# A two-layer expert network with attention: down products in array halves, slots given out by groups of tokens

## The edit

- Slots are given out group by group (4 tiles, 512 tokens) with running counts by expert: an expert gets a new tile when its last one is full. Rows of a group are scattered as soon as its slots are known. The steps are interleaved with the shared products on every engine.
- The zero fills are cut into three regions, and x comes in four parts instead of two. A fill moves 1056 floats a partition instead of 512.
- Slot 2p of a pair and slot 2p+1 are neighbours in HBM: partition p reads and writes 2 rows in one piece.
- The expert stage loads the two down weight blocks of a pair from HBM, 64 x 256 floats each, one into partitions 0 to 63 and one into 64 to 127. One transpose puts both h side by side, and each down product uses 64 rows of the array, with an output bank of its own. `hp` and its masks are gone; the copy of the transposed h moves from ScalarE to VectorE.
- SyncE loads rows and down weights in both layers; GpSimd stores layer 0's results.

```diff
 def route_and_shared(nc, mem, io, st, layer):
...
+        last_group = (0, NG // 2 - 1, NG - 1)
+        bounds = [0] + [E + GT * K * (g + 1) for g in last_group]
+        fills = [(b - a) * XW // ZERO for a, b in zip(bounds, bounds[1:])]
...
@@ sync
+                for r in range(3):
+                    if r == 1:
+                        load_x(2)
+                        load_x(3)
+                    rows = io.sorted_x[bounds[r] * P:bounds[r + 1] * P, :].rearrange("(p r) d -> p (r d)", p=P)
+                    for i in range(fills[r]):
+                        sp.dma_start(rows[:, i * ZERO:(i + 1) * ZERO], zeros).then_inc(zeros_out[r], 16)
@@ gpsimd
-            for k in range(K):
-                for t in range(NT):
-                    if t % (NT // 2) == 0:
-                        pool.wait_ge(rows_ready, 2 * k + t // (NT // 2) + 1)
...
+            for g in range(NG):
+                if first_layer and (g == 0 or g - 1 in last_group):
+                    r = last_group.index(g - 1) + 1 if g else 0
+                    pool.wait_ge(zeros_out[r], 16 * fills[r])
...
+                pool.wait_ge(rows_ready, g + 1)
+                for k in range(K):
+                    for t in range(g * GT, (g + 1) * GT):
+                        pool.indirect_dma_start(io.sorted_x[:, :], bass.IndirectOffsetOnAxis(ap=st.rows[:, k, t:t + 1], axis=0),
+                                                xn[:, t, :], None).then_inc(scattered, 16)
@@ vector, layer 0 (layer 1: choose and open_tiles one group ahead)
+                for g in range(NG):
+                    choose(g)
+                    gate(g, 0)
+                    if g:
+                        add_shared(g - 1, 0)
+                    if g + 1 < NG:
+                        normalise(g + 1)
+                    open_tiles(g)
+                    gate(g, 1)
+                    take_logits(g)
+                    if g:
+                        add_shared(g - 1, 1)
+                    place_tiles(g)
...
+                    gate(g, 2)
+                    take_rows(g)
+                    gate(g, 3)
+                    advance(g)
@@ tensor, layer 0
+                for g in range(NG):
+                    up(g, 0)
+                    if g:
+                        down(g - 1, 0)
+                    count(g)
+                    up(g, 1)
+                    if g:
+                        down(g - 1, 1)
+                    base(g)
+                    up(g, 2)
+                    planes(g)
+                    up(g, 3)
+                    if g + 1 < NG:
+                        flip_x(g + 1, 0)
+                        flip_x(g + 1, 1)
+                        logits_of(g + 1)
...
 def experts(nc, mem, io, st, layer):
...
+        dn = [m.sb(n + f"dn{i}", [P, D]) for i in range(4)]
-        hT = [m.sb(n + f"hT{i}", [P, 2, P]) for i in range(2)]
+        hT = [m.sb(n + f"hT{i}", [P, P]) for i in range(2)]
-        p_y = [m.ps(n + f"p_y{i}", [P, 2, D]) for i in range(2)]
+        p_h = [t[:, 2 * P:3 * P] for t in p_u]
+        p_y = [m.ps(n + f"p_y{i}", [P, 2, 512]) for i in range(2)]
-        src = io.sorted_x.rearrange("(i j p) d -> i p j d", j=2, p=P)
+        src = io.sorted_x.rearrange("(i p j) d -> p i j d", j=2, p=P)
...
@@ sync
+            def load_dn(p, q):
+                if not isinstance(p, int) or p >= 4:
+                    sp.wait_ge(down_done, p - 4 + 1)
+                _, at = nc.values_load_multi_w_load_instructions(
+                    st.where_dn[0:1, ds(2 * p, 2)], engines=(mybir.EngineType.SP,), min_val=0, max_val=(E - 1) * F,
+                    skip_runtime_bounds_check_because=held)
+                for j in range(2):
+                    sp.dma_start(dn[q][j * F:(j + 1) * F, :], io.tables["dn"][ds(at[j], F), :]).then_inc(dn_in[q], 16)
...
+            with sp.Fori(0, NPAIR // 4 - 2) as i:
+                for q in range(4):
+                    load_dn(4 * i + 4 + q, q)
+                    load_x(4 * i + 7 + q, (q + 3) % 4)
@@ gpsimd
+                else:
+                    pool.dma_start(slots_out[p, :, :, :], y[p % 4][:, :, :]).then_inc(y_out[p % 4], 16)
@@ tensor
                     pe.wait_ge(xT_copied, p + 3)
+                    wait(pe, hT_copied, p + 1)
...
-                    pe.wait_ge(hp_done, p + 3)
-                    for j in range(2):
-                        last = nc.tensor.transpose(p_h[b][:, j * P:(j + 1) * P],
-                                                   hp[b][:, j, :, :].rearrange("p a f -> p (a f)"), st.ident[:, :])
-                    last.then_inc(hT_done, 1)
+                    pe.wait_ge(h_done, p + 3)
+                    nc.tensor.transpose(p_h[b], h[b][:, :, :].rearrange("p j f -> p (j f)"), st.ident[:, :]).then_inc(hT_done, 1)
...
+                    pe.wait_ge(dn_in[q3], (p - q3) * 8 + 32)
                     wait(pe, y_ready, p - 1)
                     for j in range(2):
-                        last = nc.tensor.matmul(p_y[c2][:, j, :], hT[c2][:, j, :], st.dn[:, ds(at[2 + j], D)],
-                                                start=True, stop=True, skip_group_check=True)
+                        last = nc.tensor.matmul(p_y[c2][:, j, 0:D], hT[c2][j * F:(j + 1) * F, :], dn[q3][j * F:(j + 1) * F, :],
+                                                start=True, stop=True)
```

More of the change, by code:

```diff
@@ L136, in route_and_shared @@
         tot = spare_dn.take(NT)
[L137 to L141, removed]
+        total = spare_dn.take(1, rows=E)
+        fresh = spare_dn.take(1, rows=E)
+        fresh_b = spare_dn.take(2, BF16, rows=E)[:, 0:1]
+        opened_b = spare_dn.take(2, BF16, rows=E)[:, 0:1]
+        filled = spare_dn.take(1, rows=E)
+        tile1 = spare_dn.take(1, rows=E)
+        jump = spare_dn.take(1, rows=E)
+        step1 = spare_dn.take(1, rows=E)
+        end = spare_dn.take(1, rows=E)
+        junk = spare_dn.take(GT, rows=E)
+        filled_b = spare_dn.take(P, BF16, rows=E)
+        tile1_b = spare_dn.take(P, BF16, rows=E)
+        jump_b = spare_dn.take(P, BF16, rows=E)
         past = spare_dn.take(NX, BF16, rows=E)
+        passed = spare_dn.take(NX, I32)
         eid = spare_dn.take(NX)
-        eoff = spare_dn.take(NX)
         xn = m.sb(n + "xn", [P, NT, XW])
         hT = [m.sb(n + f"hT{i}", [P, HC, GT * P]) for i in range(2)]
-        lgT = [hT[1][:, i, :] for i in range(2)]
-        p_lg = [m.ps(n + f"p_lg{i}", [P, 512]) for i in range(NB)]
-        p_g, p_u = (p_lg[0], p_lg[2]), (p_lg[1], p_lg[3])
+        p_g = [m.ps(n + f"p_g{i}", [P, 512]) for i in range(2)]
+        p_u = [m.ps(n + f"p_u{i}", [P, 512]) for i in range(2)]
+        p_d = m.ps(n + "p_d", [P, 512])
         p_t = [m.ps(n + f"p_t{i}", [P, 512]) for i in range(2)]
[L153 to L157, removed]
+        p_r = m.ps(n + "p_r", [P, 512])
+        p_lg = p_r[:, 0:GE]
+        p_jump = p_r[:, GE:2 * GE]
+        p_rank = p_t[0][:, 0:GE]
+        p_tile = p_t[0][:, GE:2 * GE]
         if first_layer:
-            x_in = [m.sem(n + f"x_in{i}") for i in range(2)]
+            x_in = [m.sem(n + f"x_in{i}") for i in range(4)]
             consts_in = m.sem(n + "consts_in")
@@ L289, in _ @@
[L289 to L304, removed]
+                nc.vector.scalar_tensor_tensor(x2, p_d[:, :], 0.5, x2, ALU.mult, ALU.add).then_inc(added, 1)
@@ new lines, in normalise, with choose @@
+            def normalise(g):
+                if first_layer and g % 2 == 0:
+                    v.wait_ge(norm_link, 3 * (g // 2 + 1))
+                    v.wait_ge(rstd_ready, g // 2 + 1)
+                for t in range(g * GT, (g + 1) * GT):
+                    nc.vector.tensor_scalar(xn[:, t, 0:D], X[:, t * D:(t + 1) * D], st.mean[:, t:t + 1],
+                                            st.rstd[:, t:t + 1], ALU.subtract, ALU.mult).then_inc(xn_ready, 1)
+            def choose(g):
+                v.wait_ge(lg_copied, g + 1)
+                link(nc.vector.tensor_tensor(biased.rearrange("p (t e) -> p t e", e=E),
+                                             logits[:, g * GE:(g + 1) * GE].rearrange("p (t e) -> p t e", e=E),
+                                             st.bias[:, :].unsqueeze(1).broadcast_to([P, GT, E]), ALU.add))
+                for t in range(GT):
@@ L410, in _ @@
-            with v.Fori(0, (groups - 4) // 2) as i:
-                for par in range(2):
-                    shared_step(2 * i + 4 + par, par)
-            if late:
-                shared_step(groups - 1, (groups - 1) % 2)
+                links[0] += GT
+                v.wait_ge(chain, links[0])
+                at = top_at.rearrange("p (t j) -> p t j", j=8)
+                link(nc.vector.tensor_copy(top_f, at.rearrange("p t j -> p j t")[:, 0:K, :]))
+                for k in range(K):
+                    nc.vector.tensor_tensor(hot[:, k * GE:(k + 1) * GE].rearrange("p (t e) -> p t e", e=E),
+                                            st.iota_e[:, :].unsqueeze(1).broadcast_to([P, GT, E]),
```

(225 more changed lines are left out.)

513 lines of the change are left out of this document (173 added, 340 removed).

## The computation

```python
def ffn(x):                                   # x: 16 x 256 tokens of 256 -> n = 4096 tokens
    logits = flat @ router_w                  # 64 experts
    scores = softmax(logits)
    topk_idx = top_k(logits + router_bias, 4)
    topk_scores = scores[topk_idx] / scores[topk_idx].sum(-1)
    g = silu(flat @ wg[e]);  u = flat @ wu[e]         # 256 -> 64 for each expert e
    routed = sum(comb[n, e] * ((g * u) @ wd[e]))      # 64 -> 256
    shared = sum over 2 of (silu(flat @ swg) * (flat @ swu)) @ swd   # 256 -> 256 -> 256
    return routed + shared

x = x + 0.5 * ffn(layernorm(x))               # layer 0
x = x + attention(layernorm(x))               # 16 heads, 8 of keys and values, rotary, causal
x = x + 0.5 * ffn(layernorm(x))               # layer 1, the same weights
```

## The kernel as it stood

| | us |
|---|---|
| median of 3 runs (lowest, highest) | 1571.35 (1570.59, 1573.68) |
| the profiled execution | 1565.98 |
| its span in the trace | 1564.2 |
| TensorE busy in the span | 1259.0 |
| VectorE busy | 930.4 |
| ScalarE busy | 759.2 |
| GpSimd busy | 772.8 |

### Its profile

One profiled execution on the slowest core, in us unless ns is written; L12 is line 12 of the kernel. 1 busy time (PEld: TensorE's weight loads), 2 busy tenths in 40 slices (PEclk: granted clock), 3 DMA queues, 4 the chain that ended last, 5 costly groups with the idle time before them and its releaser, 6 DMA issues. The chain is left out here.

```text
span 1564.2 us, 28340 instructions
## 1 busy us (share of the span) xinstructions
PE 1259.0 (80%) x7751; PEld 877.6 (56%) x7807; DVE 930.4 (59%) x2645; ACT 759.2 (49%) x1474; POOL 772.8 (49%) x865
## 2 busy tenths in 40 slices
PE   1797995799999358988898898688896399999851
PEld 1353553799999234555554554335454399988721
DVE  5879211233333378999999995678711156555449
ACT  1310110477676139888898888320110166666500
POOL 2048776000000577677777641108877477777710
PEclk9989998899999679999999999889898699999965
DMA  9852753577777311111111100002293376766568
GB/s 356 337 196 73 312 198 124 173 221 221 220 220 223 127 44 48 35 47 34 47 34 47 34 1 1 1 11 87 97 377 143 113 215 215 214 210 209 166 226 331
DMA packets 137602, 234.07 MB, mean 150 GB/s; under 512 B 17616, under 2 KB 100176, under 8 KB 135888
## 3 DMA queue, kind: packets, MB, share of 16 engines
q1 hardware_dynamic: 103088, 150.76, 29.8%
q0 software_dynamic: 27648, 76.58, 14.1%
q10 hardware_dynamic: 6816, 6.12, 1.2%
HBM read 118.32 MB, written 115.08 MB: 149 GB/s over the span
## 5 line engine op out<-in xcount | busy, mean ns | idle before, releaser
L245 POOL DMA_INDIRECT sorted_x<-r_xn,rows x256 | 277.5, 1084 | 201.8 <-issue 83.4
L482 PE MATMUL r_p_lg<-up,sup 128*128 128x512 f32 (+1 forms) x480 | 223.6, 623 | 22.2 <-DVE r_hT L261 22.2
L676 POOL DMA_INDIRECT results<-e_y,e_dest x192 | 185.6, 966 | 74.6 <-issue 45.4
L710 PE MATMUL e_p_u<-up,e_xT 128*128 x1536 | 205.4, 277 | 0.0
L772 DVE TENSOR_TENSOR e_h<-e_sg,e_p_u 128x128 f32<-128x128 f32 x192 | 55.2, 287 | 252.2 <-ACT e_sg L746 252.1
L726 PE MATMUL e_p_y<-dn,e_hT 128*128 x768 | 197.6, 380 | 0.0
L710 PEld LDWEIGHTS e_p_u<-up,e_xT 128*128 128x128 f32 x1536 | 189.1, 194 | 0.7 <-issue 0.6
L1166 DVE TENSOR_REDUCE a_mx<-a_p_s 128x2 f32<-128x512 f32 x256 | 172.2, 682 | 14.7 <-PE a_p_s L1421 13.0
L482 PEld LDWEIGHTS r_p_lg<-up,sup 128*128 128x128 f32 x480 | 95.2, 201 | 141.0 <-issue 111.4
L703 PE MATMUL e_p_x<-ident,e_xt 128*128 128x128 f32 x768 | 118.2, 278 | 65.7 <-DMA e_xt<-sorted_x 65.2
L758 ACT ACTIVATE e_y<-e_p_y 128x512 f32<-128x512 f32 x192 | 114.7, 597 | 111.2 <-PE e_p_y L726 84.0
(11 more groups left out here) (195 smaller groups left out, 2228.9 us busy)
## 6 DMA issues: line engine op xcount, KB each, us to landing
e_xt<-sorted_x SPq DMA_DIRECT2D x192, 264.0 KB, 2.8
sorted_x<-dn SPq DMA_DIRECT2D x99, 256.0 KB, 2.1
results<-e_y SPq DMA_DIRECT2D x96, 256.0 KB, 2.2
c_yk<-results SPq DMA_DIRECT2D x16, 1024.0 KB, 7.8
dn<-in_dn SPq DMA_DIRECT2D x2, 4096.0 KB, 14.5
up<-in_up SPq DMA_DIRECT2D x2, 4096.0 KB, 25.0
up<-in_up SPq DMA_DIRECT2D x8, 1024.0 KB, 16.0
x_res<-in_x SPq DMA_DIRECT2D x2, 2048.0 KB, 13.8
```

The source lines that it names most:

```text
L245: pool.indirect_dma_start(io.sorted_x[:, :], bass.IndirectOffsetOnAxis(ap=st.rows[:, k, t:t + 1], axis=0), xn[:, t, :], None).then_inc(sca ...
L482: last = nc.tensor.matmul(dst[c % 2][:, :], st.sup[:, kc, w, c * P:(c + 1) * P], xnT[:, ds(g * GW + kc * GT * P, GT * P)], start=(kc == 0) ...
L676: pool.indirect_dma_start(io.results[:, :], bass.IndirectOffsetOnAxis(ap=dest[:, i:i + 1], axis=0), y[p % 4][:, j, :], None).then_inc(y_ou ...
L710: last = nc.tensor.matmul(p_u[c2][:, j * P:(j + 1) * P], xT[c2][:, j, c, :], st.up[:, ds(at[j] + c * 2 * F, 2 * F)], start=(c == 0), stop= ...
```

## Timing with the edit

The kernel now needs 0.77% more time.

The kernel takes 1583.94 us (median of 5 runs, 1581.06 to 1587.45) against 1571.35 us before (1570.59 to 1574.25). The ratio is 1.0077, 95% interval 1.0056 to 1.0099: slower by 0.8%. The span in the trace grew from 1564.2 to 1582.1 us; the traced run of before was 5 us faster than its median, so the traces differ by 17.9 us where the medians differ by 12.6.

What follows compares the result with a forecast made beforehand. The DMA engines were to bound layer 0's experts and GpSimd's indirect stores layer 1's. Savings of 35 + 5 + 25 + 18 = 83 us off 1571 gave 1488 us; predicted 1492 us, 8 in 10 between 1450 and 1540.

Steps and rivals of the forecast that it cites:

- Routing by groups: Routing, both layers: scatters hide behind the shared products, a group takes 26 us; 25 us saved in layer 0, 18 in layer 1.
- The DMA engines then set the rate: Layer 0's experts: with TensorE faster, DMA bytes bound a pair, about 1.9 us reckoned, 2.05 us expected; 35 us saved.
- The way to slower that was named: Both expert stages: SyncE's reads and three transfers exceed 2.8 us a pair, group chains eat routing's gain; 1600 us, slower 0.08.
- TensorE needs 1.8 us a pair: Layer 0's experts: overlapping halves save 0.5 us and one dropped transpose of h 0.1 us, from 2.42 us a pair.
- Layer 1's experts held by GpSimd: Layer 1's experts: two indirect stores of 1.20 us each keep GpSimd at 2.41 us a pair; 5 us saved.

## Afterwards

### Why the prediction was wrong

The prediction was 1492 us, range 1450 to 1540, with 0.9 on faster; measured were 1584 us, 0.8% slower. The main cause: in the expert stages SyncE has to read two expert numbers and issue three transfers a pair, one after the other. That is 2.6 us of its own time (a median pair of layer 0), and in the changed kernel's trace its instructions follow each other without a wait, so it sets a pair at 2.69 us in layer 0 and 2.77 in layer 1, where 2.40 and 2.49 us were had before. With one read of eight numbers in four pairs in place of a read in each, and nothing else changed, the kernel took 1526.1 us.

- **Routing by groups, 43 us to be saved.** Right: 26.6 us in layer 0 (25 forecast) and 14.1 us in layer 1 (18 forecast). A group was put at 26 us and took 26.0 in layer 0 and 25.4 in layer 1. GpSimd's 16 scatters of a group fit into that time, at 1.01 us of busy time each; that they would be slower beside a busy VectorE did not show (1.08 before). No run took this part of the change away alone.
- **"The DMA engines then set the rate", 2.05 us a pair in layer 0, 35 us to be saved.** This step failed. The DMA engines were busy 0.80 and could do more: with the row loads issued by ScalarE they ran at 0.94 and 297 GB/s in place of 246, and the pair fell to 2.23 us. The sum priced bytes and matmuls, but put the engine that issues at nothing: on the changed kernel's trace a down issue is 0.47 us, a row issue 0.43 us, and 0.86 us (median, layer 0) lie ahead of the down issues, 0.47 of them the read. Before, SyncE waited 1.15 us a pair, between issues of 0.38 us, and so looked free. With one read of eight numbers in four pairs a pair lost 0.38 us, at least 0.38/0.75 = 0.51 us for each read taken away, and in the trace a read with the short gap behind it takes 0.53 us in the mean. In the Trainium skill, "DMA: Bandwidth & Descriptors", section "Latency and other measured facts", a register read (`tensor_load`) has a floor of about 600 ns. The trace differs: a read of one number took 0.27 us, of two 0.47 and of eight 0.53 at the least. The price of the bytes was near: 1.9 us a pair was reckoned, and 0.94 of 2.23 us is 2.1 us. It rested on 355 GB/s from a stretch in which other loads ran beside the zero fills; the fills almost alone ran at 337 in the 40 us behind it.
- **The way to slower that was named** was this one, with over 2.8 us a pair. The mechanism was right, with slower at 0.08; SyncE's instructions were not added up for it. The time it gave, 1600 us, does not follow from its own terms: 2.8 us a pair against 2.42 in both layers is 73 us, and without a gain in routing that is 1571 + 73 = 1644 us. Measured were 54.5 us between the first and last transposes of the two stages, beside a routing that kept its gain of 40.7.
- **TensorE needs 1.8 us a pair.** Too low: where nothing else held it, it took 2.23 us. The halves do overlap, but only part of the time came back. From the start of a pair's down products to the next pair's transposes there were 0.87 us before and 0.63 us with the reads taken away; 0.5 us had been booked. The transpose of h that went, booked at 0.1 us, gave 0.02 us: one transpose and the step to the first down product took 0.20 us where two took 0.22, and from the row transposes to the first up product there were 0.49 us where there had been 0.44 (one pair of each, at 373 us). The Trainium skill, "TensorE: Matmul & The Clock Gate", section "Why this matters for your kernels", has small-K matmuls in separate row groups run concurrently; the trace agrees in kind: four down records of 428 ns each lie within 0.70 us. So even without SyncE's limit, layer 0 had (2.40 - 2.23) x 96 = 16 us to give and not 35.
- **Layer 1's experts held by GpSimd, 2.41 us a pair.** Nearly right for the floor: with SyncE relieved, by no reads or by one read in four pairs, the stage ran at 2.46 us against 2.49 before. But the changed kernel never came to it; SyncE cost 27.4 us there between the first and last transposes. The end of the stage gave 4.9 us back, as GpSimd's last store began 12.3 us after the last transposes where it had begun 17.2 after them: at the slower pace GpSimd fell less far behind.
- **GpSimd's stores of layer 0 at no cost.** They were not in the sum at all. After the last of them all engines and the DMA engines stand from 521 to 529 us, for 7.9 us in which GpSimd executes a single DRAIN, the instruction that ends its part of the stage. With these stores moved to ScalarE the gap was 2.2 us instead of 10.5, and the ratio to before fell from 1.0077 to 1.0044.

The books: -40.7 us in routing, +27.1 and +27.4 us from SyncE's pace, +7.9 us at the seam to attention, -4.9 us at the end of layer 1 and +1.1 elsewhere: +17.9 us, the difference of the traces. Left open: why a read takes longer in some stages than in others (mean 0.50 us in layer 0, 0.59 in layer 1, which is most of the way from 0.86 to 1.00 us), and why TensorE takes longer than before over the row transposes and the step to the down products.

### What to carry to other kernels

Add up the issuing engine's own time for each turn of a loop, its register reads and every issue, as for a compute engine; when a change gives it more than one issue, that sum is a term like the matmuls'. An engine in whose queue the trace shows only short issues is not free: look at the distance from one issue to the next and at what is released in it. Where addresses come from data, read them for several turns at once. Look also at the end of a stage in which GpSimd issued transfers.

### What the runs showed of the hardware

- SyncE's issue of a down block took 0.32 us for 16 rows of 1 KB and 0.47 us for 64. The rows alone do not set it: the row issue, of 128 pieces of 2.1 KB, took 0.43 us beside the long ones and 0.35 beside the short ones. The Trainium skill, "DMA: Bandwidth & Descriptors", section "Issuing engines are not separate DMA queues", says that several issuing engines save only issue time, "which is usually small relative to the DMA itself". The trace agrees on what is saved and not on its weight here: moving one issue of 0.43 us a pair to ScalarE took 0.46 us off a pair of 2.69 in layer 0 and 52 us off the kernel.
- A register read by SyncE took 0.27 us for one number (median), 0.47 us for two and 0.53 us at the least for eight, all in layer 0's experts; the same read of two numbers had a mean between 0.50 and 0.81 us from stage to stage and kernel to kernel.
- GpSimd's DRAIN at the end of a stage took 7.89 us behind 96 plain stores that it had issued in layer 0, and 6.90 us behind the 192 indirect stores of layer 1, there in the kernel before as well; where ScalarE issued layer 0's stores, GpSimd's DRAIN of that stage took 0.03 us. Behind the same stage with stores from SyncE or ScalarE the next began 2.2 us after the last issue. It does not go by the number of transfers alone: behind the 128 scatters of a routing stage it took 1.3 us.
